# Another order for the nine second Fourier steps of x among the tap products

**Profiler page.** How to read it: one execution, slowest core, us unless ns; L and a number is a source line. 1 busy time by engine, 2 the same in 40 slices (tenths; PEclk the granted TensorE clock), 3 DMA queues, 4 the chain that set the end, 5 groups by cost and what they waited for, 6 DMA issues and landing times.

```text
span 663.2 us, 9808 instructions
## 1 busy us (share of the span) xinstructions
PE 591.1 (89%) x3208; PEld 386.3 (58%) x3208; DVE 483.7 (73%) x955; ACT 404.5 (61%) x597; POOL 310.6 (47%) x354
## 2 busy tenths in 40 slices
PE   6938788987685989999999999999999999999996
PEld 2615485756464644546775654776655588453585
DVE  7989886533578857988567796848879795768782
ACT  3875763232443549886548786673978773687760
POOL 3805786584424554433436352364632352753451
PEclk9859997998876859999999999999999999999999
DMA  8883032772250000000000000000000000000000
GB/s 268 297 288 87 9 97 73 198 201 73 94 223 1 1 0 1 2 0 1 0 1 17 8 4 5 1 0 1 17 9 9 0 1 0 17 8 9 0 15 18
DMA packets 19997, 34.14 MB, mean 51 GB/s; under 512 B 7273, under 2 KB 13931, under 8 KB 18219
## 3 DMA queue, kind: packets, MB, share of 16 engines
q1 hardware_dynamic: 15563, 29.33, 13.9%
q10 hardware_dynamic: 4384, 4.20, 2.1%
HBM read 21.81 MB, written 10.65 MB: 49 GB/s over the span
## 4 chain that ended last, share of the span: by engine, by line
PE 66%; DVE 13%; ACT 11%; issue 4%; DMA 3%; POOL 1%; SPq 1%; DVEq 0%; ACTq 0%; POOLq 0%
PE banks L837 21%; PE banks L929 8%; PE banks L934 8%; PE banks L884 4%; PE banks L906 4%; PE banks L860 3%; PE banks L896 3%; ACT arena L948 3%; PE banks L771 3%; PE banks L666 2%; PE banks L706 2%; PE banks L869 2%; DVE arena L1561 2%; DMA scr_z<-arena 2%; DVE stats L1473 2%
## 5 line engine op out<-in xcount | busy, mean ns | idle before, releaser
L1296 POOL TENSOR_TENSOR arena<-arena 128x1024 f32<-128x1024 f32 x64 | 125.4, 1959 | 158.4 <-ACT arena L1158 157.4
L837 PE MATMUL banks<-arena 128*128 128x512 f32 x384 | 176.2, 601 | 5.2 <-issue 3.6
L837 PEld LDWEIGHTS banks<-arena 128*128 128x128 f32 x384 | 70.4, 191 | 83.6 <-issue 77.4
L1158 ACT ACTIVATE arena<-arena 128x1024 f32<-128x1024 f32 x64 | 73.5, 1149 | 7.4 <-DVE arena L1559 3.3
L1160 ACT ACTIVATE arena<-arena 128x1024 f32<-128x1024 f32 x64 | 73.5, 1149 | 2.1
L1561 DVE SCALAR_TENSOR_TENSOR arena<-arena 128x1024 f32<-128x1024 f32 x48 | 64.0, 1334 | 1.7
L1269 POOL TENSOR_SCALAR arena<-mv 128x1 f32<-128x1 f32 (+1 forms) x40 | 14.5, 361 | 102.1 <-DVE mv L1474 100.8
L929 PE MATMUL banks<-arena 128*128 128x256 f32 x256 | 58.5, 381 | 2.6 <-DVE tok L1597 1.2
L1060 ACT ACTIVATE tok<-tok,arena,rstd 128x256 f32<-128x256 f32 x48 | 27.9, 598 | 51.5 <-POOL arena L1274 50.7
L934 PE MATMUL banks<-arena 128*128 128x256 f32 x256 | 58.0, 380 | 0.0
L1046 ACT COPY arena<-banks 128x512 f32<-128x512 f32 (+1 forms) x64 | 34.1, 532 | 38.8 <-PE banks L829 28.7
(11 more groups left out here) (179 smaller groups left out, 1077.9 us busy)
## 6 DMA issues: line engine op xcount, KB each, us to landing
scr_x<-arena SPq DMA_DIRECT2D x16, 256.0 KB, 8.2
arena<-scr_x SPq DMA_DIRECT2D x4, 1024.0 KB, 7.7
scr_z<-arena ACTq DMA_DIRECT2D x14, 256.0 KB, 3.9
tok<-in_x SPq DMA_DIRECT2D x8, 256.0 KB, 5.0
arena<-scr_z SPq DMA_DIRECT2D x4, 512.0 KB
out<-tok SPq DMA_DIRECT2D x16, 128.0 KB, 1.7
arena<-scr_z SPq DMA_DIRECT2D x2, 640.0 KB
arena<-in_imat SPq DMA_DIRECT2D x1, 1152.0 KB, 5.3
```

The lines of the kernel that those rows point to most:

```text
L837: ins = mm(bk[:, cols_of], w[:, k, P * m:P * m + P], src[:, k, cols_of], start=(k == 0), stop=(k == KC - 1))
L1158: fn(ebuf[m % 2], sxb[m % 2], ACT.Prelu, bias=negt[:, n % 2, h:h + 1], alpha=FAR).then_inc(s_ranked, 1)
L1296: tt(sxb[m % 2], sim[:, n % 2, h, 0:XR].unsqueeze(2).broadcast_to((P, XR, NKEYS)), sim[:, n % 2, FH + h, :].unsqueeze(1).broadcast_to((P, ...
```

**Old kernel.**

| what | value |
|---|---|
| median of 3 executions | 662.24 us |
| time of the profiled execution | 665.01 us |
| its span in the profile | 663.2 us |
| TensorE busy | 591.1 us (89%) |
| VectorE, ScalarE, GpSimd busy | 483.7, 404.5, 310.6 us |
| TensorE busy in 50 to 60 us | 9.00 us, granted clock 1.00 |
| TensorE, VectorE, ScalarE, GpSimd busy in 60 to 80 us | 14.73, 18.47, 15.51, 14.97 us |
| TensorE busy in 153 to 157 us | 0.12 us of 4, granted clock 0.99 |

**Reference program.**

```python
K  = s4d_kernel(log_A_real, A_imag, C_re, C_im, log_dt, length)   # (256, 1024) taps
Xf = rfft(x, n=2*length, axis=1)
Kf = rfft(K, n=2*length, axis=1)
y  = irfft(Xf * Kf.T, n=2*length, axis=1)[:, :length, :]
x  = layernorm(x + layernorm(x + y + x * D) * ln_w + ln_b)
```

**Modification.** The places of the nine x_second units are no longer listed one by one; they lie on a straight line, -0.542 + 0.628 k.

```diff
-         "taps": (0.811,), "x_second": (-0.5, -0.4, 0.1, 0.3, 0.5, 1.3, 2.3, 3.3, 4.3), ...
+         "taps": (0.811,), "x_second": (-0.542, 0.628), ...
...
     for k in range(FREQ):
-        steps.append((PLACE["x_second"][k], ("x_second", k)))
+        steps.append((PLACE["x_second"][0] + PLACE["x_second"][1] * k, ("x_second", k)))
```

More of the change, by code:

```diff
@@ L68 @@
          "ln_steps": (-0.501, -0.234, 0.162, 0.013, 0.361), "sines": (-2.943, -2.336), "tables": (0.152,),
-         "taps": (0.811,), "x_second": (-0.5, -0.4, 0.1, 0.3, 0.5, 1.3, 2.3, 3.3, 4.3), "skip": (1.25, 0.378), "k_first": (5.915, 0.402, 9.6, 0.247),
+         "taps": (0.811,), "x_second": (-0.542, 0.628), "skip": (1.25, 0.378), "k_first": (5.915, 0.402, 9.6, 0.247),
          "simw": (-2.4,), "x_bias": (12.0, 0.1), "values": (7.21,), "stage": (-2.151,), "keys": (7.496,),
```

**Outcome.** The kernel now needs 0.87% more time.

The changed kernel took 667.56 us (median of 11 executions, 665.77 to 671.3) against 661.71 us before (median of 11, 660.35 to 665.01). The ratio is 1.0087, with a 95% interval of 1.0069 to 1.0103: it is slower by about 5.8 us. The two profiled executions took 669.8 and 665.01 us; both lie above their medians (that of before is the slowest of its 11), so the traces are used for the stretch of the change and the medians for the total.

What follows compares the result with a forecast made beforehand. Alternating TensorE taps and ScalarE copies were taken to bound the stretch. The order gave 662.2 + 3.5 = 665.7 us; a clock loss of up to 1.6 us made about 667; predicted 666.8 us, range 664.6 to 668.6.

Steps and rivals of the forecast that it cites:

- What bounds the stretch: Between 60 and 80 us, TensorE taps (2.13 us) alternate with ScalarE's copies (3.09 us); one 1.94 us x_second per gap is free.
- The rival: Slack in later tables and taps, ScalarE's wait and GpSimd's sums absorb the shift: 662.5 us; chance within 0.5% 0.19.
- The start of T4: Taps of group 4 on TensorE: begin at about 83.9 us in place of 80.05, behind two doubled x_second pairs.
- ScalarE's copies of T4: Copies on ScalarE after the group 4 taps: forecast to start some 2.5 us later.
- The last taps and the spectra: End of the taps stretch, ahead of products and inverse steps: forecast 3.4 to 3.7 us late.
- The clock at T0: TensorE idles 4.4 us ahead of the first taps; lowered clock there likely delays all taps by up to 1.6 us.
- The total: Whole kernel: 666.8 us predicted, range 664.6 to 668.6; chance of slower 0.78.
- Nothing behind it gives time back: Behind taps and spectra, a serial stretch of products, inverse steps and transfers passes on the whole 3.5 us delay.

**Why the prediction was right in size and direction.**

**Main cause.** (T0 to T7 are the taps of the eight groups, X0 to X8 the x_second units.) The kernel went from 661.71 to 667.56 us because the new order costs 6.0 us between the first taps, T0, and the first inverse step: 50.47 us before, 56.47 us after. Of these 2.8 us come from TensorE standing idle for 4.07 us ahead of T0, which then runs mostly at half clock (7.81 us in place of 5.00). The rest comes from two pairs of x_second units that now stand between taps, X4 and X5 ahead of T2, X7 and X8 ahead of T4 (1.8 us each, less 0.4 us that is absorbed before the first inverse step). Each was shown alone. With the order of before and X3 and X4 cut to 8 of their 512 columns, so that TensorE had little to do ahead of T0, T0 took 7.75 us and the kernel 0.35% (0.21 to 0.5%) longer than before. With one pair doubled and T0 at full clock, T4 came 1.74 us later behind T0 and the kernel took 0.40% (0.23 to 0.57%) longer. With the changed order and the idle time filled by four extra matmuls, T0 took 5.00 us again and T4 came 27.77 us after T0: 24.17 before plus 3.60. This last kernel is meant below by "with the clock held".

**What bounds the stretch: right.** The forecast was that taps on TensorE and ScalarE's copies of 3.1 us alternate, and that one x_second unit per gap is free and a second one is not. One doubled pair moved the distance from T1 to T2 from 5.46 to 7.23 us. The rival, slack in the tables and copies that would absorb the shift, took up 0.3 us of that pair's 1.74.

**The start of T4: right.** It was forecast about 3.9 us late by the order alone; with the clock held it was 3.60 us late. The forecast had laid the full 1.94 us of a unit on each double. Measured are 1.8 us. ScalarE's copies of T4 were forecast 2.5 us late, less than T4 itself; with the clock held they started 32.33 us after T0 in place of 30.05, 2.28 us late. The slack is that before the change these copies also waited for a DMA (first row of before, second with the clock held):

```profile
85.93 6.32 ACT L948 COPY arena<-banks 32x128 f32<-32x128 f32 x16 [4.80 <-DMA arena<-arena]
```

```profile
88.53 6.29 ACT L954 COPY arena<-banks 32x128 f32<-32x128 f32 x16 [3.21 <-PE banks L712]
```

**The last taps and the spectra: right, a little less.** Forecast 3.4 to 3.7 us late by the order. With the clock held, the first inverse step came 53.70 us after T0, 3.23 us later than the 50.47 before.

**The clock at T0: mis-sized.** The forecast took the fall as likely and laid up to 1.6 us on it, from 4 us at a granted clock of 0.59 elsewhere. It was 2.81 us: T0 needs 5.00 us at full clock and took 7.81. The lower level lasted longer here than in those 4 us: it held from the start of T0 at 56.76 us to about 62.5 us, and the mean granted clock over the 7.81 us was 0.61. This is the term of the sum that was too small. "TensorE: Matmul & The Clock Gate" of the Trainium skill, in "HAM oscillation — how this bites in real kernels", reckons the loss as the time at the lowered clock times the part of the clock that is withheld. By that rule a part of 0.39 withheld over 7.81 us gives an estimate of 3.0 us; the trace shows 2.81 us, which agrees to within 0.3 us.

**The total: right, in part by errors that cancel.** Forecast were 666.8 us, measured 667.56. The order cost 3.2 us where 3.5 had been forecast, the clock 2.8 us where at most 1.6 had been, and the median before over 11 executions was 661.71 us, 0.5 us below that of the first three.

**Nothing behind it gives time back: wrong in single executions.** The forecast had a serial stretch behind the convolution that hands the whole shift on to the end. By the medians it does so: the stretch lost 6.0 us, and they differ by 5.85. But in the two profiled executions part of the shift was gone again by 250 us, by the clock. The first wide matmul group (L837) of before ran at the lower clock, that after the change at the full one (before first):

```profile
242.20 3.66 PE L837 MATMUL banks<-arena 128*128 128x512 f32 x4 [0.78 <-issue]
```

```profile
248.69 1.95 PE L837 MATMUL banks<-arena 128*128 128x512 f32 x4 [0.93 <-issue]
```

The shift was 6.49 us at its start and 4.8 us behind it, and was still 4.8 us at the last matmul of L934 (657.2 and 662.0 us).

**Left open.** That holding the clock at T0 gives the whole kernel 2 to 3 us back was not shown by the totals: 667.48 us with the four extra matmuls (12 executions) and 668.15 us without (6), against 662.5 us before; the ratios to before, 1.0063 (1.0035 to 1.0091) and 1.0086 (1.0059 to 1.0113), overlap.

**What to carry to other kernels.**

Units that are free in the gaps of an alternation are free once per gap. Before a second one is put there, follow which buffer it waits for: here it waited for the bounding unit's copies, started when that unit should have, and put it back by nearly its own length (1.8 us of 1.94). Work that is taken away ahead of a TensorE group that waits for another engine can cost more than it seems to free, since a gap there (4.07 us here) may bring the clock down for the group behind it, while a gap of 2.36 us did not in the run that had one.

**What the runs showed that I had not expected.**

- Nine extra matmuls ahead of T0, all onto the same 64 rows of a bank, took 7.89 us, 0.88 us each, where the four of an x_second unit, which alternate between the lower and the upper 64 rows, take 1.72 us (the spacing of the copies of X1 and X2 before) to 1.94 us, 0.43 to 0.49 us each. "TensorEngine Tiling" of the Trainium skill, in "Key Properties", says that different tiles of the array can work in parallel; the trace is in keeping with it, since the matmuls that keep to one half take twice the time each. But these also overwrite the same place each time, and no run keeps the two causes apart.
- Two units cut to 8 columns in the middle of the idle time (0.41 us of TensorE work, with 1.25 us of idle time ahead of them and 2.33 us behind) did not keep the clock up: T0 took 7.75 us. With 2.36 us of idle time behind full-size units it took 5.01 us. So the length of the last gap alone does not decide it.
- One and the same kernel can differ by more between its executions than the change is worth: with the four extra matmuls the fastest took 662.27 us and the slowest 670.61, with mean granted clocks of 0.952 and 0.941. In the traces the clock between 236 and 250 us differs, too: 1.00 with the four extra matmuls, 0.63 in the changed kernel, 0.66 before.
